# Tokenising stage: the order of the first loads, of the weight splits and of the shift row's product

**Profiler page.** One profiled execution on the slowest core, in us unless ns is written; L12 is line 12 of the kernel. 1 busy time (PEld: TensorE's weight loads), 2 busy tenths in 40 slices (PEclk: granted clock), 3 DMA queues, 4 the chain that ended last, 5 costly groups with the idle time before them and its releaser, 6 DMA issues. The chain is left out here.

```text
span 1934.1 us, 35105 instructions
## 1 busy us (share of the span) xinstructions
PE 1812.0 (94%) x10509; PEld 1566.4 (81%) x10509; DVE 1309.5 (68%) x2679; ACT 1030.6 (53%) x2238; POOL 578.9 (30%) x910
## 2 busy tenths in 40 slices
PE   5999699999999999999999985999959999999997
PEld 3788488888888788888888864898849999999996
DVE  3999576776777777776777763545247777777774
ACT  3544355555555555555555543432146666666663
POOL 2555311111111111111111103212724444444442
PEclk9999799999999999999999986999979999999999
DMA  4345422122122222222222107661678888888883
GB/s 123 120 143 169 135 87 92 56 81 92 55 83 92 64 73 92 63 74 92 64 74 92 60 8 211 196 205 63 144 218 234 230 228 236 230 231 231 231 233 74
DMA packets 170861, 255.23 MB, mean 132 GB/s; under 512 B 44864, under 2 KB 121856, under 8 KB 165696
## 3 DMA queue, kind: packets, MB, share of 16 engines
q1 hardware_dynamic: 151184, 209.93, 35.1%
q0 software_dynamic: 19632, 44.75, 10.6%
HBM read 189.49 MB, written 53.06 MB: 125 GB/s over the span
## 5 line engine op out<-in xcount | busy, mean ns | idle before, releaser
L642 POOL TENSOR_TENSOR rs<-var,aminus_half 128x4 f32<-128x4 f32 (+2 forms) x128 | 151.0, 1180 | 758.1 <-DVE var L972 758.1
L810 PE MATMUL proj_ps<-aw,hn 128*128 (+3 forms) x1146 | 296.9, 399 | 6.2 <-DVE aw L1096 3.5
L810 PE MATMUL proj_ps<-aw,o_t 128*128 (+3 forms) x1152 | 290.6, 401 | 0.0
L810 PEld LDWEIGHTS proj_ps<-aw,o_t 128*128 128x128 f32 (+1 forms) x1152 | 208.1, 185 | 48.3
L1947 PE MATMUL egu_ps<-ext_hi,ew_hi 128*128 128x256 f32 x840 | 240.1, 286 | 5.6 <-DVE ext_lo L2012 4.6
L810 PEld LDWEIGHTS proj_ps<-aw,hn 128*128 128x128 f32 (+1 forms) x1146 | 202.1, 185 | 48.5 <-issue 4.5
L1947 PE MATMUL egu_ps<-ext_lo,ew_hi 128*128 128x256 f32 x840 | 238.2, 284 | 0.0
L1947 PE MATMUL egu_ps<-ext_hi,ew_lo 128*128 128x256 f32 x840 | 237.7, 283 | 0.0
L1997 DVE TENSOR_TENSOR ew_lo<-eraw,ew_hi 128x896 fp32r<-128x896 f32 x120 | 131.2, 1093 | 79.6 <-ACT ew_hi L1890 79.6
L1947 PEld LDWEIGHTS egu_ps<-ext_hi,ew_hi 128*128 128x128 f32 x840 | 159.9, 190 | 17.5 <-issue 11.6
L810 PE MATMUL kv_ps<-aw,hn 128*128 (+1 forms) x1152 | 159.5, 283 | 0.0
(11 more groups left out here) (228 smaller groups left out, 4184.5 us busy)
## 6 DMA issues: line engine op xcount, KB each, us to landing
hn<-normed_t SPq DMA_DIRECT2D x32, 1472.0 KB, 6.8
eraw<-in_L_ffn_w SPq DMA_DIRECT2D x120, 224.0 KB, 3.1
eraw<-in_L_ffn_w SPq DMA_DIRECT2D x120, 192.0 KB, 3.4
eraw<-in_L_ffn_w SPq DMA_DIRECT2D x90, 256.0 KB, 4.4
sxt<-normed_t SPq DMA_DIRECT2D x8, 1472.0 KB, 7.6
normed_t<-ht POOLq DMA_DIRECT2D x16, 512.0 KB, 4.0
normed_t<-fht SPq DMA_DIRECT2D x16, 512.0 KB, 5.2
xin<-in_x SPq DMA_DIRECT2D x16, 460.0 KB
```

The costliest lines, as they stand in the source:

```text
L642: pool.tensor_tensor(rs[0:R, s, 0:n], var[0:R, s, 0:n], minus_half[0:R, 0:n], ALU.pow)\
L810: mm = pe.matmul(out, lhs, rhs, start=start and n == 0, stop=stop and n == len(pairs) - 1)
```

**Starting point.**

| | us |
|---|---|
| time, median of 3 runs | 1938.58 (1935.92 to 1940.52) |
| profiled execution, its own time | 1935.99 |
| span of the profiled execution | 1934.1 |
| PE busy | 1812.0 (94%) |
| DVE busy | 1309.5 (68%) |
| ACT busy | 1030.6 (53%) |
| POOL busy | 578.9 (30%) |

**Task.**

```python
def layer_norm(x, gamma, beta, eps):
    mu = jnp.mean(x, axis=-1, keepdims=True)
    var = jnp.mean(jnp.square(x - mu), axis=-1, keepdims=True)
    return (x - mu) * jax.lax.rsqrt(var + eps) * gamma + beta

def _L0_tok_ref(x, W, b, g1, b1, g2, b2):          # x (128, 375, 64), W (1024, 512)
    n_patch = T // TIN                              # 23 patches of 16 frames x 64 features
    x = x[:, :n_patch * TIN, :].reshape(bsz, n_patch, TIN * F)
    x = layer_norm(x, g1, b1, EPS)
    x = jnp.einsum('bpd,dh->bph', x, W) + b
    return layer_norm(x, g2, b2, EPS)

h = _L0_tok_ref(x, ...)
h = h + _L0_attn_ref(_layernorm(h), ...)
h = h + _L0_ffn_ref(_layernorm(h), ...)
```

**Modification.** The two columns get a semaphore of their own, and the three rows are loaded behind tile 1 instead of ahead of tile 0. GpSimd spreads `b1` behind tile 0's scale and shift. TensorE's program begins with tile 0's transposes, then the first half of the shift row's product, tile 0's projection, and the second half; that product now goes to the other buffer of the accumulator, and tile 1's projection, not tile 0's, waits until it has been read. ScalarE and VectorE split two chunks of the weight, then tile 0's transposed rows, then the other six chunks. VectorE adds the product to `b` just before it takes tile 0's projection.

```diff
--- before.py
+++ after.py
@@ -125,7 +125,8 @@
         acc = ctx.enter_context(nc.psum_tensor("acc", [P, 2, DIM], F32))
         ht_ps = ctx.enter_context(nc.psum_tensor("ht_ps", [P, 2, KC, P], F32))
 
-        consts_in = sem("consts_in")
+        cols_in = sem("cols_in")
+        rows_in = sem("rows_in")
         w_in = [sem(f"w_in{c}") for c in range(XC)]
         x_in = [sem(f"x_in{j}") for j in range(TPW)]
         b1_spread = sem("b1_spread")
@@ -158,10 +159,12 @@
         XHAT, PROJ, LN2, LN3, HT = 1, 3, 4, 5, 6
         def on_sync(sp):
             with nc.allow_non_contiguous_dma("columns of two short vectors"):
-                sp.dma_start(g1_col[:], g1.rearrange("(c p) -> p c", p=P)).then_inc(consts_in, 16)
-                sp.dma_start(b1_col[:], b1.rearrange("(c p) -> p c", p=P)).then_inc(consts_in, 16)
-            for row, vector in ((g2_row, g2), (b2_row, b2), (bias_row, b)):
-                sp.dma_start(row[:], vector.partition_broadcast(P)).then_inc(consts_in, 16)
+                sp.dma_start(g1_col[:], g1.rearrange("(c p) -> p c", p=P)).then_inc(cols_in, 16)
+                sp.dma_start(b1_col[:], b1.rearrange("(c p) -> p c", p=P)).then_inc(cols_in, 16)
+
+            def load_rows():
+                for row, vector in ((bias_row, b), (g2_row, g2), (b2_row, b2)):
+                    sp.dma_start(row[:], vector.partition_broadcast(P)).then_inc(rows_in, 16)
 
             def load_weights():
                 for c in range(XC):
@@ -183,6 +186,8 @@
                     load(at)
                     if first(at, 1):
                         load_weights()
+                    elif first(at, 2):
+                        load_rows()
             tile_steps(sp, 0, step)
 
         def on_gpsimd(pool):
@@ -193,10 +198,11 @@
                 pool.memset(eps[:, n:n + 1], value).then_inc(consts_set, 1)
             pool.wait_ge(consts_set, 6)
 
-            pool.wait_ge(consts_in, 16 * 5)
-            for c in range(XC):
-                pool.tensor_scalar(b1_wide[:, c, :], zeros[:], b1_col[:, c:c + 1], None, ALU.add)\
-                    .then_inc(b1_spread, 1)
+            def spread_b1():
+                pool.wait_ge(cols_in, 16 * 2)
+                for c in range(XC):
+                    pool.tensor_scalar(b1_wide[:, c, :], zeros[:], b1_col[:, c:c + 1], None, ALU.add)\
+                        .then_inc(b1_spread, 1)
 
             def power(n, at):
 
@@ -228,15 +234,17 @@
                 for n, lag in enumerate((0, PROJ, LN2)):
                     if at := back(u, i, lag):
                         power(n, at)
+                        if n == 0 and first(at, 1):
+                            spread_b1()
                 if at := back(u, i, HT):
                     store(at)
             tile_steps(pool, HT, step)
 
         def on_scalar(act, between):
 
-            def weights_high():
-                act.wait_ge(consts_in, 16 * 5)
-                for c in range(XC):
+            def weights_high(chunks):
+                act.wait_ge(cols_in, 16 * 2)
+                for c in chunks:
                     act.wait_ge(w_in[c], 16)
                     act.activation(w_hi[:, c, :], w_raw[:, c, :], ACT.Identity, scale=g1_col[:, c:c + 1])\
                         .then_inc(w_hi_ready, 1)
@@ -270,7 +278,7 @@
                     x = xin[0:rows_of(at[1]), at[1] % 3, :]
                     normalise(0, at, x, x, xhat_ready)
                     if first(at, 1):
-                        weights_high()
+                        weights_high(range(0, 2))
                 if at := back(u, i, LN3):
                     R = rows_of(at[1])
                     if not first(at, 2):
@@ -279,16 +287,20 @@
                     normalise(2, at, norm3[0:R, at[1] % 2, :], h_sb[0:R, number(at), :], norm3_ready)
                 if at := back(u, i, XHAT):
                     patches_high(at)
+                    if first(at, 1):
+                        weights_high(range(2, XC))
                 if at := back(u, i, LN3):
                     h_high(at)
             tile_steps(act, LN3, step, between)
 
         def on_tensor(pe, between):
-            pe.wait_ge(b1_spread, XC)
-            for c in range(XC):
-                pe.wait_ge(w_in[c], 16)
-                mm = pe.matmul(acc[:, 0, :], b1_wide[:, c, :], w_raw[:, c, :], start=c == 0, stop=c == XC - 1)
-            mm.then_inc(bias_mm, 1)
+            def bias_product(chunks):
+                for c in chunks:
+                    pe.wait_ge(b1_spread, c + 1)
+                    pe.wait_ge(w_in[c], 16)
+                    mm = pe.matmul(acc[:, 1, :], b1_wide[:, c, :], w_raw[:, c, :], start=c == 0, stop=c == XC - 1)
+                if XC - 1 in chunks:
+                    mm.then_inc(bias_mm, 1)
 
             def patches_t(at):
                 i, R = at[1], rows_of(at[1])
@@ -306,7 +318,7 @@
             def project(at):
                 i, R = at[1], rows_of(at[1])
                 pe.wait_ge(xt_lo_done, 2 * number(at) + 2)
-                if first(at, 1):
+                if first(at, 2) and not first(at, 1):
                     pe.wait_ge(bias_ready, 1)
                 if not first(at, 2):
 
@@ -334,22 +346,38 @@
             def step(u, i):
                 if at := back(u, i, XHAT):
                     patches_t(at)
+                    if first(at, 1):
+                        bias_product(range(0, XC // 2))
+                        project(at)
+                        bias_product(range(XC // 2, XC))
                 if at := back(u, i, LN3):
                     h_t(at)
-                if at := back(u, i, XHAT + 1):
+                if (at := back(u, i, XHAT + 1)) and not first(at, 1):
                     project(at)
             tile_steps(pe, LN3, step, between)
 
         def on_vector(dve, between):
 
-            def weights_low():
-                for c in range(XC):
+            def weights_low(chunks):
+                for c in chunks:
                     dve.wait_ge(w_hi_ready, c + 1)
                     dve.scalar_tensor_tensor(w_lo[:, c, :], w_raw[:, c, :], g1_col[:, c:c + 1],
                                              w_hi[:, c, :].bitcast(F32), ALU.mult, ALU.subtract).then_inc(w_ready, 1)
+
+            def whole_bias():
+                dve.wait_ge(rows_in, 16 * 3)
                 dve.wait_ge(bias_mm, 1)
-                dve.tensor_tensor(bias_row[:], acc[:, 0, :], bias_row[:], ALU.add).then_inc(bias_ready, 1)
+                dve.tensor_tensor(bias_row[:], acc[:, 1, :], bias_row[:], ALU.add).then_inc(bias_ready, 1)
                 dve.wait_ge(bias_ready, 1)
+
+            def patches_low(at):
+                k, R = at[1] % 2, rows_of(at[1])
+                for half in range(2):
+                    dve.wait_ge(xt_hi_done, 2 * number(at) + half + 1)
+                    chunks = slice(half * KC, half * KC + KC)
+                    dve.tensor_tensor(xt_lo[:, k, chunks, 0:R], xt_ps[:, 2 * k + half, :, 0:R],
+                                      xt_hi[:, k, chunks, 0:R].bitcast(F32), ALU.subtract)\
+                        .then_inc(xt_lo_done, 1)
 
             def statistics(n, at, source):
 
@@ -368,19 +396,17 @@
             def step(u, i):
                 new, to_h = back(u, i, 0), back(u, i, LN2)
                 if (at := back(u, i, XHAT)) and first(at, 1):
-                    dve.wait_ge(consts_in, 16 * 5)
-                    weights_low()
-                if at := back(u, i, XHAT + 1):
-                    k, R = at[1] % 2, rows_of(at[1])
-                    for half in range(2):
-                        dve.wait_ge(xt_hi_done, 2 * number(at) + half + 1)
-                        chunks = slice(half * KC, half * KC + KC)
-                        dve.tensor_tensor(xt_lo[:, k, chunks, 0:R], xt_ps[:, 2 * k + half, :, 0:R],
-                                          xt_hi[:, k, chunks, 0:R].bitcast(F32), ALU.subtract)\
-                            .then_inc(xt_lo_done, 1)
+                    dve.wait_ge(cols_in, 16 * 2)
+                    weights_low(range(0, 2))
+                    patches_low(at)
+                    weights_low(range(2, XC))
+                if (at := back(u, i, XHAT + 1)) and not first(at, 1):
+                    patches_low(at)
                 projected = back(u, i, PROJ)
                 if at := projected:
                     k, R = at[1] % 2, rows_of(at[1])
+                    if first(at, 1):
+                        whole_bias()
                     dve.wait_ge(acc_done, number(at) + 1)
                     dve.tensor_tensor(proj[0:R, k, :], acc[0:R, k, :], bias_row[0:R, :], ALU.add)\
                         .then_inc(proj_ready, 1)
```

**Estimate beforehand.** The prediction took a chain in the first 46 us, not throughput, as the bound. Its steps ended projection 1 near 42.0 us instead of 45.72: 3.7 us saved of 1938.6, so 1934.9 us, range 1931.5 to 1938.5.

**After the run.** The kernel needs nearly the same time, 0.2% less.

| | before | after |
|---|---|---|
| time, median, us | 1938.58 (1934.83 to 1940.73, 17 runs) | 1935.18 (1930.68 to 1937.38, 17 runs) |
| span of the profiled execution, us | 1934.1 | 1928.8 |
| second projection over, tile 3's transposes begin, us | 45.72 | 40.68 |

The changed kernel is faster by about 0.2%: the ratio is 0.998, with a 95% interval of 0.9973 to 0.9988, so 2.3 to 5.2 us of 1938.58; the medians differ by 3.4 us.

The account below looks back on a forecast made before the run.

Parts of the forecast that it names:

- the normalising of tile 0: At the kernel's start: tile 0 lands 3 to 4 us earlier, its normalising ends near 16.5 us instead of 20.15.
- projection 0: On TensorE behind the first half of the shift product: takes 5.6 us, to 29 us.
- the second half of the shift product: On TensorE behind projection 0: about 3.4 us, to 32.5 us.
- a new gap: TensorE before tile 2's transposes: about 1.9 us, tile 2's normalising standing behind tile 1's casts on ScalarE.
- The prediction's reading of the old order: Kernel before: TensorE does the whole shift product from 16.68 to 26.6 us, then idles 3.94 us until tile 1's transposes.
- the first half of the shift product: On TensorE behind tile 0's transposes: at the lower clock until about 23.5 us, weight splits by then nearly through.
- what is won stays won: After the first 46 us TensorE is busy 19.91 of 20 us until the stage's tail, so the gain should remain.
- tile 0's arrival: At the kernel's start: without the three row loads ahead, tile 0 lands 3 to 4 us earlier than 16.11 us.
- The way to a slower end: Rows delay tile 2, second projection at lower clock, full 4 us gap returns: 1942.5 us; chance of slower 0.06.

**Why the prediction held, and where a step of it was off.**

The prediction was 1934.9 us, 3.7 us saved, with the gain fixed in the first 46 us of the kernel and carried to the end. The measured median is 1935.18, 3.4 us below the 1938.58 before, ratio 0.998 (0.9973 to 0.9988).

**The main cause is the load order.** Three broadcast rows of 256 KB each stood ahead of tile 0 and of the weight on the same queue. With them behind tile 1, tile 0 came at 12.36 us instead of 16.11; over all traces it came at 15.31 to 16.11 us with the rows first and at 11.63 to 12.39 with the rows behind. The new load order put alone into the kernel before, with the waits that it needs, took 1933.98 us against 1936.99, ratio 0.9984 (0.9975 to 0.9993), and its second projection was over at 40.86 us; with the whole change it was over at 40.68, and in two traces of the kernel before at 45.72 and 44.45. The new order of the work put alone, with the rows first again, took 1936.76 us, ratio 0.9998 (0.9989 to 1.0007). In the kernel before the DMA engines were fully busy from 12 to 16 us, while tile 0 and the weight were still on their way, as the row of busy time by stretch shows (the last two numbers are the DMA share and GB/s).

```profile
12.00:16.00 4.00, 0.00 (x0) 0.00 (x0) 0.00 (x0) 0.00 (x0) 4.00 (x8) 1.00 1.05 259
```

The Trainium skill, "DMA: Bandwidth & Descriptors", section "Queues, rings and completion order", says that each DMA engine consumes the descriptors of a ring in their order. The arrival times agree with that: 768 KB taken from the front, and tile 0 landed 3.75 us earlier.

**Step by step.** The prediction had the normalising of tile 0 end near 16.5 us (it was 16.46), projection 0 take 5.6 us (5.9), the second half of the shift product 3.4 (3.44, from 28.00 to 31.44), and a new gap of about 1.9 us before tile 2's transposes, since tile 2's normalising stands behind tile 1's casts on ScalarE (1.86). The timeline of ScalarE and VectorE in the changed kernel shows that wait:

```profile
28.12 0.69 DVE L387 BATCH_NORM_STATS2 st<-xin 112x6 f32<-112x512 f32 x1 [2.70 <-issue]
...
32.08 1.07 ACT L265 CAST xt_hi<-xt_ps 128x512 fp32r<-128x512 f32 x2 [4.16 <-PE xt_ps L314]
...
33.03 1.25 ACT L255 ACTIVATE xin<-xin,shift,rstd 112x1024 f32<-112x1024 f32 x1
```

ScalarE sits idle for 4.16 us until TensorE has transposed tile 1, and only after those casts comes to tile 2. With the second half of the shift product moved behind tile 1's transposes the gap went away, the second projection was over at 39.06 us, and the kernel took 1931.69 us against 1936.99 for the kernel before, ratio 0.9974 (0.9962 to 0.9985). The prediction's reading of the old order left out tile 0's transposes, 26.41 to 27.45 us, which stand between the product and the gap of 3.94 us; its sum does not rest on that.

**The term that was mis-sized** is the first half of the shift product. The prediction had it run at the lower clock and last until about 23.5 us, which is about what comes out if the low clock holds as long after the first matmul as in the trace of the kernel before; it was over at 22.09. TensorE's clock is read from the weight loads: while the granted clock is at its lower level of 1.2 GHz one of this product takes 0.34 us, at 2.4 GHz 0.19. The clock column of the rows by stretch reads 1.00 before the first rise too, and does not show it; where that column reads 0.51, from 34 to 36 us in the kernel before, the weight loads of the projection take 0.33 us. In the kernel before, whose first matmul starts at 16.68 us:

```profile
21.94 0.34 PEld L290 LDWEIGHTS acc<-w_raw,b_wide 128*128 128x128 f32 x1 [0.52 <-issue]
22.55 0.19 PEld L290 LDWEIGHTS acc<-w_raw,b_wide 128*128 128x128 f32 x1 [0.28 <-issue]
```

and in the changed kernel, whose first one starts at 16.51:

```profile
19.13 0.34 PEld L301 LDWEIGHTS acc<-w_raw,b_wide 128*128 128x128 f32 x1 [0.52 <-issue]
...
19.92 0.19 PEld L301 LDWEIGHTS acc<-w_raw,b_wide 128*128 128x128 f32 x1 [0.45 <-issue]
```

The rise came 5.6 to 5.9 us after the start in one and 3.0 to 3.4 in the other; in a second trace of the kernel before it came after 4.7 to 5.1, so part of the difference is the execution's and not the kernel's. The Trainium skill, "TensorE: Matmul & The Clock Gate", Part 1, says that the monitor behind the clock runs freely, so that the point of the rise depends on where the first matmul falls. That the point moves between two traces of one kernel agrees. Whether the rest belongs to the new start is open: the variant with the second half of the product moved, which starts TensorE the same way, also had an early rise, after 2.6 to 3.1 us.

**Luck in the number.** The 3.7 us came so near to 3.4 in part by luck. The prediction counted from 45.72 us, an execution of the kernel before whose second projection was over 1.27 us later than in its second trace, to 42.0 us, which is 1.32 us later than the 40.68 measured. The two nearly cancel. Single executions also scatter by more than the gain: the changed kernel's 17 lie between 1930.68 and 1937.38 us, and the profiled one was the fastest. That what is won stays won holds to the tail of the first stage (5.04 us at tile 3, 5.05 in the tail); behind it single executions differ, and the medians give 3.4.

**Credit for the parts.** The prediction rested the gain on tile 0's arrival, which bounds the new order: TensorE's first transposes at 16.51 us waited for tile 0's normalising. It did not ask what the load order would give without the new order of the work. In the old order two chains lead to VectorE's add of the shift row, behind which tile 1's statistics stand: the shift product, which starts with the first weight chunk, and the weight splits, which start behind tile 0's normalising. In the kernel before they ended within 0.4 us of each other. With the new load order alone both arrivals came earlier (the weight at 12.12 us instead of 16.68, tile 0 at 11.63 instead of 16.11), the add came at 21.69 us instead of 26.62, and the gain was nearly all there, 3.0 us of 3.4, as far as these intervals tell. The reordering starts TensorE with tile 0, the later of its two starts, and adds a gap of 1.86 us, and so gave back what it won by projecting tile 0 earlier and at the full clock; a gain of its own is inside the uncertainty of these runs.

**The way to a slower end** that the prediction named, the rows delaying tile 2 and the clock falling in the gap, did not come. VectorE did sit idle for 2.70 us before tile 2's statistics (until 28.12), but tile 2's normalising was held by the casts until 33.03 anyway, and projection 1 ran from 35.10 to 40.68 us, 5.6 us, as at the full clock before.

**What to carry to other kernels.**

Where several transfers share a queue at the start, put what the first compute needs ahead of constants that are first read later; here moving 768 KB was worth 3.0 us by itself (1.4 to 4.8). Give what the first compute needs a semaphore of its own, or it goes on waiting for the constants that were moved. When a change moves loads and work at once, follow the chain once for each part alone, and look for a second chain that ends just ahead of the first: in the old order the weight's and tile 0's chains ended within 0.4 us of each other, and in the new order tile 0 starts TensorE. When a product is moved to fill idle time, check that another engine's in-order program does not open a gap behind it; an independent product belongs in that gap.

**What the runs showed of the hardware.**

The loads of single tiles after the weight keep only about a third of the DMA engines busy. In the changed kernel, while tile 1 and the last of the rows were under way, the row by stretch shows a share of 0.32 and 133 GB/s, where the row of the kernel before, shown further up, has 1.05 and 259:

```profile
18.00:20.00 2.00, 2.00 (x6) 1.03 (x5) 2.00 (x4) 1.73 (x4) 2.00 (x4) 1.00 0.32 133
```

The Trainium skill, "DMA: Bandwidth & Descriptors", section "Why a DMA increments its semaphore by 16 and not by 1", says that a transfer runs on the largest number of engines, 16 at most, that divides the outermost dimension of both sides. A tile's main piece is 5 sequences by 23 patches on the one side and 115 rows on the other, which by that rule makes 5 engines of 16, an estimated share of 0.31. The measured 0.32 agrees; no run here changed the shape of that load.

In these traces TensorE's clock fell behind a gap of about 4 us and not behind one of about 2. In the kernel before TensorE idled 3.94 us before tile 1's transposes, and its granted clock was 0.51 from 34 to 36 us. With the new load order alone it idled 4.14 us there, and the clock was 0.68 from 27 to 32 us. In the changed kernel it idled 1.86 us before tile 2's transposes, and the clock stayed at 1.00 from 34 to 38 us.
